# Another order of TensorE's work in an attention loop, and the value buffer 64 bytes further on

**Trace summary.** How to read it: one execution, slowest core, us unless ns; L and a number is a source line. 1 busy time by engine, 2 the same in 40 slices (tenths; PEclk the granted TensorE clock), 3 DMA queues, 4 the chain that set the end, 5 groups by cost and what they waited for, 6 DMA issues and landing times.

```text
span 1160.5 us, 24092 instructions
## 1 busy us (share of the span) xinstructions
PE 1147.3 (99%) x8292; PEld 1076.5 (93%) x8292; DVE 857.2 (74%) x2601; ACT 624.9 (54%) x1794; POOL 66.6 (6%) x81
## 2 busy tenths in 40 slices
PE   9999999999999999999999999999999999999996
PEld 8999999999999999999999999888888888888885
DVE  6786676676766766766767788777887887878776
ACT  7766665665656656566656577534333333333332
POOL 3000000000000000000000002300000001000000
PEclk9999999999999999999999999999999999999999
DMA  7040100001001001000010001402020211202001
GB/s 228 19 158 10 36 2 34 27 9 36 27 9 36 27 9 36 14 22 27 9 36 27 9 27 45 138 1 73 22 73 19 73 64 45 72 18 73 19 19 36
DMA packets 38480, 48.33 MB, mean 42 GB/s; under 512 B 2472, under 2 KB 27752, under 8 KB 38440
## 3 DMA queue, kind: packets, MB, share of 16 engines
q1 hardware_dynamic: 38440, 47.83, 13.2%
HBM read 34.15 MB, written 12.88 MB: 41 GB/s over the span
## 4 chain that ended last, share of the span: by engine, by line
PE 93%; DVE 3%; ACT 2%; issue 1%; DMA 0%; POOL 0%; SPq 0%; POOLq 0%; DVEq 0%; ACTq 0%
PE bank L97 76%; PE bank L652 9%; PE bank L670 5%; PE bank L720 1%; ACT attn_prob L817 1%; PE bank L712 1%; PE bank L1273 1%; PE bank L1274 1%; DMA raw<-wq_first 0%; DVE raw L1697 0%; DVE raw L1717 0%; DVE wo_area L1664 0%; DVE attn_neg_s L990 0%; DVE raw L1707 0%; DVE attn_o_sb L963 0%
## 5 line engine op out<-in xcount | busy, mean ns | idle before, releaser
L817 ACT ACTIVATE attn_prob<-attn_neg_s,attn_neg_max 128x128 f32<-128x128 f32 x512 | 198.7, 390 | 105.5 <-DVE attn_neg_max L990 105.5
L97 PE MATMUL bank<-x1t_in,split_area 128*128 128x256 f32 x1908 | 239.4, 281 | 0.5 <-DVE split_area L963 0.3
L97 PEld LDWEIGHTS bank<-x1t_in,split_area 128*128 128x128 f32 x1908 | 226.5, 189 | 1.1 <-issue 0.5
L97 PE MATMUL bank<-wo_area,attn_o_sb 128*128 128x256 f32 x1536 | 191.5, 281 | 0.0
L97 PEld LDWEIGHTS bank<-wo_area,attn_o_sb 128*128 128x128 f32 x1536 | 184.1, 189 | 0.2
L963 DVE TENSOR_TENSOR turned<-bank,turned 128x512 fp32r<-128x512 f32 x128 | 82.5, 685 | 96.8 <-ACT turned L803 96.5
L1597 ACT ACTIVATE wo_area<-raw 128x512 fp32r<-128x512 f32 (+2 forms) x97 | 60.8, 628 | 158.3 <-DVE raw L1717 94.0
L97 PE MATMUL bank<-wo_area,split_area 128*128 128x512 f32 x552 | 142.0, 391 | 0.7 <-DVE wo_area L1664 0.6
L803 ACT ACTIVATE turned<-bank 128x512 fp32r<-128x512 f32 x128 | 69.9, 595 | 128.7 <-PE bank L670 128.7
L652 PE MATMUL bank<-attn_kt,attn_q_sb 128*128 128x128 f32 x1024 | 124.8, 275 | 0.0
L97 PEld LDWEIGHTS bank<-wo_area,split_area 128*128 128x128 f32 x552 | 101.1, 188 | 20.8 <-DVE wo_area L1664 1.6
(11 more groups left out here) (180 smaller groups left out, 1654.6 us busy)
## 6 DMA issues: line engine op xcount, KB each, us to landing
attn_xt_raw<-x_t SPq DMA_DIRECT2D x16, 256.0 KB, 2.6
attn_x_res<-x SPq DMA_DIRECT2D x16, 256.0 KB, 2.9
x_dram<-x_cur SPq DMA_DIRECT2D x16, 256.0 KB, 3.0
x1t_dram<-x1t_cur SPq DMA_DIRECT2D x16, 256.0 KB, 2.1
x1t_in<-x1t_dram SPq DMA_DIRECT2D x8, 512.0 KB, 6.8
ffn_x_res<-x_dram SPq DMA_DIRECT2D x8, 512.0 KB, 3.9
out<-ffn_summed SPq DMA_DIRECT2D x7, 512.0 KB, 2.8
raw<-wo SPq DMA_DIRECT2D x4, 512.0 KB, 4.9
```

The lines of the kernel that those rows point to most:

```text
L97: last = eng.matmul(out, stationary(a, c), moving(b, c), start=start and m == 0, stop=stop and m == n - 1, skip_group_check=True)
L817: last = act.activation(out, src, ACT.Exp, bias=neg_max[:, n:n + 1], scale=-1.0, accum_out=row_sum[:, n:n + 1])
```

**Old kernel.**

| | us |
| --- | --- |
| time, median of 3 runs (lowest, highest) | 1163.01 (1163.01, 1163.38) |
| the profiled execution, its time | 1162.33 |
| the profiled execution, its span | 1160.5 |
| TensorE matmuls busy | 1147.3 (99%) |
| VectorE busy | 857.2 (74%) |
| ScalarE busy | 624.9 (54%) |
| all waits of TensorE for other engines | 1.3, 1.2, 1.1, 0.6, 0.3, 0.3, 0.2 |
| one exponential of a 128x128 tile on ScalarE, mean | 0.390 |
| one copy of queries on ScalarE (seen in the timeline) | 0.57 |

**Computes.**

```python
# attention: H, HK, HD, WIN = 16, 4, 128, 64
q = (x @ Wq).reshape(B, nb, WIN, HK, nrep, HD)
k = (x @ Wk).reshape(B, nb, WIN, HK, HD)
v = (x @ Wv).reshape(B, nb, WIN, HK, HD)
kcat = jnp.concatenate([k_prev, k], axis=2)      # this window and the one before
vcat = jnp.concatenate([v_prev, v], axis=2)
scores = jnp.einsum('bnqhrd,bnkhd->bnhrqk', q, kcat) * scale
attn = jax.nn.softmax(jnp.where(allowed, scores, NEG), axis=-1)
out = jnp.einsum('bnhrqk,bnkhd->bnqhrd', attn, vcat).reshape(B, T, H * HD) @ Wo
x = _layernorm(x + out)
# experts: top 2 of 8 by x @ gate_w.T, each a low-rank change to shared up, gate and down
x = _layernorm(x + experts(x))
```

**Change tried.** TensorE's order within a set was: turn, scores of the next set, queries two sets ahead, head output, keys or values, output product of the set one back. It becomes: scores of the next set, output product of the set two back, keys, turn, queries, head output, values. ScalarE's and VectorE's programs are put in an order to match: both copies of queries stand between the two banks of exponentials, the key copy stands ahead of the high parts of the probabilities, and the maxes and the carrying of keys stand ahead of the low parts. The first turn keeps its place. Some waits of queries and keys are stated at other places. The value buffer begins at byte 128 of its line and no longer at 64.

```diff
--- before.py
+++ after.py
@@ -49,7 +49,7 @@
 LEAD = 48
 WARM = 9
 LINE = 512
-APART_X, APART_V, APART_Q, APART_O, APART_DOWN, APART_Y = 448, 64, 192, 64, 448, 64
+APART_X, APART_V, APART_Q, APART_O, APART_DOWN, APART_Y = 448, 128, 192, 64, 448, 64
 BIG = 3e38
 EPS = 1e-5
 HI, LO = 0, 1
@@ -583,10 +583,8 @@
                     if isinstance(s, int) and s == 0:
                         pe.wait_ge(w_lo, AT_WQ0[b])
                     need(pe, q_copied, 2 * s + b - 1)
-                    if g == 1:
-                        need(pe, k_copied, 2 * i + b + 1)
-                    if isinstance(s, int) and s == 0:
-                        pe.wait_ge(k_copied, b + 1)
+                    if g == 0:
+                        pe.wait_ge(k_copied, 2 * i + b + 1)
                     if g == 2 and not (isinstance(i, int) and i == 0):
                         pe.wait_ge(v_lo, 2 * i + b + 1)
                     for h in range(2 * b, 2 * b + 2):
@@ -598,7 +596,9 @@
 
             def project_k(i):
                 for b in range(2):
-                    pe.wait_ge(q_copied, 8 * i + b + 1)
+                    pe.wait_ge(q_copied, 8 * i + b - 1)
+                    if b == 0:
+                        pe.wait_ge(xt_lo, i + 1)
                     for g in range(2 * b, 2 * b + 2):
                         last = product(pe, qp[b][:, (g % 2) * GT:(g % 2 + 1) * GT],
                                        lambda a, c: wk_sb[:, a, c, g * HD:(g + 1) * HD],
@@ -693,6 +693,8 @@
                     need(pe, y_read, i)
                 if isinstance(i, int) and i == 0:
                     pe.wait_ge(w_lo, AT_WO[g])
+                elif g >= 2 and not isinstance(i, int):
+                    pe.wait_ge(w_lo, AT_WO[g])
                 for t in range(TT):
                     for h in range(REP):
                         last = product(pe, yp[:, t * D:(t + 1) * D],
@@ -723,11 +725,18 @@
 
             def group(i, first, last):
                 for g in range(KV):
-                    transpose_prob(i, g)
+                    if first and g == 0:
+                        transpose_prob(i, g)
+                    if not (last and g == 3):
+                        scores(i + (g + 1) // KV, (g + 1) % KV)
+                    if not (first and g < 2):
+                        project_out(i - (g < 2), (g - 2) % KV)
+                    if g == 2 and not last:
+                        project_k(i + 1)
+                    if not (first and g == 0):
+                        transpose_prob(i, g)
                     if g == 3 and not first and not last:
                         transpose_x1(i - 1)
-                    if not (last and g == 3):
-                        scores(i + (g + 1) // KV, (g + 1) % KV)
                     if not (last and g >= 2):
                         project_q(i + (g + 2) // KV, (g + 2) % KV)
                     if last and g == 3:
@@ -745,17 +754,12 @@
                     if last and g == 1:
                         pe.wait_ge(early.masks_staged, 1)
                         spread_max(pe, early, mp, keep.ones)
-                    if g == 2:
-                        if not last:
-                            project_k(i + 1)
-                        if last:
-                            transpose_x1(i - 1)
+                    if g == 2 and last:
+                        transpose_x1(i - 1)
                     if g == 3 and not last:
                         project_v(i + 1)
                         if not first:
                             gate_logits(i - 1)
-                    if not (first and g == 0) and not (last and g == 3):
-                        project_out(i - (g == 0), (g - 1) % KV)
 
             warm_up()
             first_keys()
@@ -866,6 +870,8 @@
                     if last and g == 2:
                         act.wait_ge(q_done, 8 * NG)
                         split_for_pool(0, 1)
+                    if g == 2 and not last:
+                        copy_k(i + 1)
                     prob_hi(i, g)
                     if first and g == 0:
                         split_q(3)
@@ -889,22 +895,20 @@
                         stage_weight(act, early, sp[1])
                     nxt = (i + (g + 1) // KV, (g + 1) % KV)
                     nxt2 = (i + (g + 2) // KV, (g + 2) % KV)
-                    for b in range(2):
-                        if not (last and g == 3):
-                            exps(*nxt, b)
-                        if not (last and g >= 2) and not (first and g == 0):
-                            copy_q(*nxt2, b)
+                    if not (last and g == 3):
+                        exps(*nxt, 0)
                     if first and g == 0:
+                        exps(*nxt, 1)
+                    if not (last and g >= 2):
                         copy_q(*nxt2, 0)
                         copy_q(*nxt2, 1)
+                    if not (first and g == 0) and not (last and g == 3):
+                        exps(*nxt, 1)
                     out_hi(i, g)
                     if g == 1 and not last:
                         xt_hi_of(i + 1)
-                    if g == 2:
-                        if not last:
-                            copy_k(i + 1)
-                        if last:
-                            copy_x1t(i - 1)
+                    if g == 2 and last:
+                        copy_x1t(i - 1)
                     if g == 3 and not last:
                         v_hi_of(i + 1)
                     if nearly and g in (1, 3):
@@ -1078,9 +1082,14 @@
                     nearly = isinstance(i, int) and i == NG - 2
                     if last and g == 3:
                         weights_of(dve, early, sp[0])
-                    prob_lo(i, g)
+                    if first and g == 0:
+                        prob_lo(i, g)
                     if not (last and g == 3):
                         maxes(*nxt)
+                    if g == 2 and not last:
+                        carry_k(i + 1)
+                    if not (first and g == 0):
+                        prob_lo(i, g)
                     if last and g == 2:
                         tile_sum(dve, early)
                     if last and g == 3:
@@ -1092,8 +1101,6 @@
                         split_q(3)
                     elif first:
                         split_o(g - 1)
-                    if g == 2 and not last:
-                        carry_k(i + 1)
                     if g == 1 and not first:
                         norm_stats(i - 1)
                     if not (last and g == 3):
```

**Estimate beforehand.** TensorE was taken to bound the kernel, busy 1147.3 of 1160.5 us. 1163.0 us plus 1.5 gave 1164.5, less about 1 for small waits near the end: 1163.5 us, between 1157.5 and 1168.5.

**Effect.** New time over old: 1.004, so close to no change.

The changed kernel takes 1167.56 us (median of 6 runs, 1166.62 to 1168.83), the kernel before 1163.03 us beside it (1162.41 to 1163.38). The ratio is 1.004, with a 95% interval of 1.003 to 1.005. The change costs 4.5 us.

The account below looks back on a forecast made before the run.

Parts of the forecast that it names:

- the case that came true: Whole kernel: slower than the kernel before, chance 0.30, beside 0.32 for faster and 0.38 for within 0.2%.
- The loop stays free of waits: 0 us.: Attention loop: turn and queries, 3.66 us, cover the low parts at 2.55 us, and copied queries precede the scores; 0 us.
- the rivals: Loop's head output and output products: 2304 matmuls closing half the gap from 116 to 112 ns, 5 us back; faster overall 0.32.
- 1 to 2 us more waiting at the start.: Start of attention: first output product moves a set later, so sets 1 and 2 cover copies less; 1 to 2 us more.
- Less about 1 us for small waits near the end.: Near the end: the earlier scores may hide small waits, about 1 us less.
- The calculation of cover: Loop, turn to head output: 0.87 us of turn plus 2.79 of queries, 3.66 us, cover the 2.55 us to the last low part.
- The value buffer, given 0 us with 2 us either way: The 768 matmuls of the head output: the value buffer's new place changes them by 0 us, give or take 2 us.

**Why the prediction was right in its range and wrong in its reason.**

The main cause of the 4.5 us is one wait in the last group of attention. In set 2 of that group there are neither keys nor queries left to compute, so the new order puts the head output (probabilities times values) directly behind the turn (the transposes of the probabilities); and VectorE, which has to make the low parts between the two, was held for 3.03 us in a subtraction of 128x256 numbers that takes 0.42 us when GpSimd does not run one of its own at the same time. TensorE stood idle for 3.14 us and then ran for some 3.5 us at 1.2 GHz, which cost about 1.6 us more. With only that subtraction moved one set later the kernel took 1163.75 us, and with an output product put between turn and head output as well 1162.60 us, against 1167.56 us as changed and 1163.01 to 1163.03 us before.

The time that was forecast was 1163.5 us, with a range up to 1168.5. The range held 1167.56 us, but the forecast's middle was 4 us short, and the case that came true had only a chance of 0.30.

"The loop stays free of waits: 0 us." This was right but for one wait of 0.34 us in group 1. The forecast had the low parts ready 2.55 us after the turn's start, the head output at 3.66 and the next scores at 5.06; in a set of the changed kernel they came after 2.56, 3.61 and 5.03 us. The loop even gained 1.2 us in 14 groups. The forecast had a gain among the rivals only, 5 us from faster matmuls of the head output and output products. That is not what came: these pieces kept their 1.41 to 1.42 and 2.82 us, and the step from the turn to the next piece fell from 0.87 to 0.79 us.

"1 to 2 us more waiting at the start." This was about right: the scores of set 2 waited 0.6 us for the copied queries, and at the first turn of group 1 the kernel was 1.0 us behind. With the scores ahead of the turn, the wait for the copies came a piece earlier.

"Less about 1 us for small waits near the end." This is the step that failed. It was given with no row behind it, and its sign was wrong: the end lost 4.6 us. The calculation of cover, 0.87 us of turn and 2.79 us of queries against 2.55 us of ScalarE and VectorE, was made for the loop and not made again for the last group, where the diff itself keeps the condition that leaves out the queries in sets 2 and 3. There the cover is 0.87 us against 2.55, a wait of up to 1.7 us that could be read off before the run. (With the subtraction out of VectorE's way it was 0.98 us, since the first half of the head output needs only the first half of the low parts.) In the kernel before, the scores were the cover in that place.

The other part could not be read so simply. The loss beyond about 1 us came from VectorE and GpSimd. In the kernel before, VectorE's subtraction started at 718.96 us and GpSimd's at 718.99, with 0.03 us between them. The new order let ScalarE make the high part for GpSimd about 0.5 us earlier (started at 717.15 and not 717.63), GpSimd started at 718.52, and VectorE's instruction, from 718.82 on, did not end before 721.85. When GpSimd's work was put later instead, this instruction took 0.42 us again, but the normalising of probabilities was held for 3.37 us and the kernel took 1169.56 us. The Trainium skill, "SBUF — State Buffer", section "Who interferes with whom", says that a VectorE instruction with two inputs in SBUF contends with a GpSimd instruction that reads SBUF, that the ports the two share are an exclusive lock, and that the order of issue decides who is held. The trace agrees, with 3.03 and 3.37 us for instructions of 0.42 and 0.70 us that began after GpSimd's, and with 0.42 us for the one that began 0.03 us ahead of it. The kernel before shows it too: a normalising that began at 723.97 us, while GpSimd's subtraction ran until 725.07, took 1.65 us and not 0.70. With the output product alone moved, GpSimd was done at 724.19 us, and the normalising that began at 724.57 took 0.69. VectorE's maxes, which have one input in PSUM, kept their 0.21 us each from start to start beside GpSimd in the kernel before (721.10 to 722.80 us).

The changed order of VectorE added to the lateness: the eight maxes now stand ahead of the low parts, and they ran for 1.70 us between the held subtraction and the first low part. No run put them back behind the low parts, so what this costs beside the held subtraction is not shown. With that subtraction moved the maxes were done before ScalarE's high parts came, and cost nothing.

The value buffer, given 0 us with 2 us either way, had no effect that can be measured: with it back at byte 64 the kernel took 1166.96 us (1165.12 to 1168.76) and the loop 635.55 us against 635.88.

The output product alone, put between turn and head output, was no cure while VectorE was late: 1166.41 us, with 2.6 us of idle time behind it. So the missing cover is the smaller part, about 1 us: with VectorE in time, 1163.75 us without and 1162.60 us with the output product there.

**What to carry to other kernels.**

When an order of work is changed, cover has to be reckoned at the first and last iterations as well as in the loop: list, for each condition that leaves a piece out, what then stands between a producer and its consumer. Where two engines share something, an instruction off the critical path can come to hold one on it after a shift of half a microsecond; look in the trace before for instructions of VectorE and GpSimd that begin nearly together and for one of VectorE that takes longer beside GpSimd than elsewhere (1.65 us and not 0.70 here), and give the longer one a place where nothing on VectorE is urgent. Work moved into a gap of TensorE only moves the idle time behind it, as long as what the gap waits for is late.

**What the runs showed of the hardware.**

An idle time of TensorE can cost more than itself. Behind idle stretches of 3.1 us (the changed kernel), 2.6 us (one output product in the gap) and 2.5 us (GpSimd later), the pieces ran slow; behind 3.2 us in the profiled execution with the value buffer put back they did not, and the granted clock stayed 1.00. So the fall does not come in each execution. The spread of the times goes with it: the four executions of the changed kernel with a mean granted clock of 0.997 took 1166.62 to 1167.63 us, the two with 0.995 took 1168.20 and 1168.83; with the value buffer put back, 0.998 and 0.999 went with 1165.48 and 1165.12 us, 0.997 with 1166.89 to 1167.92, and 0.995 with 1168.76. Where the clock fell in executions that were not profiled is not shown. The Trainium skill, "TensorE: Matmul & The Clock Gate", section "What's actually happening", says that a block of the hardware sets the clock by how busy TensorE has been of late, and that its watch is not reset when a kernel starts, so that the moment of a change varies. The trace agrees with the first, with 0.50 after idle time; the execution in which the clock did not fall fits the second, but no run here shows why it did not.

Of the 3.8 us that VectorE's moved subtraction gave back, 2.2 us are idle time (3.14 us less 0.98), and about 1.6 us the clock, which did not fall behind the shorter wait.

An instruction of VectorE that is held is shown as busy, for 3.03 us here, so the busy shares hide it. What shows it is a duration several times that of its form, which ends shortly after an instruction of GpSimd: 0.3 us after it for the subtraction of 0.42 us, and 0.5 to 0.6 us after it for the normalising of 0.70 us, in the kernel before, in the changed one and with GpSimd's work put later.
